# Eight zero products fewer, five weighted buffers, three GpSimd inputs and a new list of steps in a decoder block

**Profiler page.** How to read it: one execution, slowest core, us unless ns; L and a number is a source line. 1 busy time by engine, 2 the same in 40 slices (tenths; PEclk the granted TensorE clock), 3 DMA queues, 4 the chain that set the end, 5 groups by cost and what they waited for, 6 DMA issues and landing times.

```text
span 202.0 us, 4319 instructions; the slowest of 8 cores (199.9 to 202.0 us)
## 1 busy us (share of the span) xinstructions
PE 174.5 (86%) x1512; PEld 132.2 (65%) x1512; DVE 161.4 (80%) x266; ACT 148.4 (73%) x444; POOL 124.1 (61%) x161
## 2 busy tenths in 40 slices
...
GB/s 133 256 311 82 72 237 277 294 336 73 312 0 0 0 129 99 294 34 0 0 3 7 181 109 0 0 0 0 3 0 0 3 2 2 3 3 0 3 0 52
DMA packets 8153, 16.72 MB, mean 83 GB/s; under 512 B 786, under 2 KB 5666, under 8 KB 7620
## 3 DMA queue, kind: packets, MB, share of 16 engines
...
...
## 4 chain that ended last, share of the span: by engine, by line
PE 33%; ACT 24%; POOL 13%; DVE 13%; issue 8%; DMA 7%; POOLq 0%; ACTq 0%; DVEq 0%
ACT d_ps L1281 6%; POOL weighted L1856 6%; POOL u_sb L1832 5%; ACT decay L1281 4%; PE y_ps L899 4%; ACT L1185 4%; DVE state L1439 4%; DMA b_rows<-bc_rows_dram 3%; ACT c_rows L1328 3%; DVE u_ps L1439 3%; PE bank L755 3%; PE u_ps L878 2%; PE bank L804 2%; PE y_ps L1023 2%; PE bank L774 2%
## 5 line engine op out<-in xcount | busy, mean ns | idle before, releaser
L1832 POOL TENSOR_TENSOR u_sb<-dtx,b_rows 128x512 f32<-128x512 f32 x40 | 51.5, 1307 | 12.7 <-DVE b_rows L1416 9.6
L1856 POOL TENSOR_TENSOR weighted<-state,c_rows 128x512 f32<-128x512 f32 x40 | 50.3, 1273 | 5.7 <-PE y_ps L899 4.2
L1281 ACT ACTIVATE d_ps<-dt,negA 128x127 f32<-128x127 f32 x160 | 48.5, 356 | 4.4 <-DVE state L1439 4.1
L1439 DVE TENSOR_TENSOR_SCAN state<-d_ps,u_sb 128x512 f32<-128x512 f32 x40 | 47.8, 1207 | 1.4 <-issue 0.8
L899 PE MATMUL y_ps<-ident,weighted 128*128 128x128 f32 x256 | 38.0, 292 | 4.1 <-POOL weighted L1856 3.7
L899 PEld LDWEIGHTS y_ps<-ident,weighted 128*128 128x128 f32 x256 | 30.8, 150 | 9.1 <-POOL weighted L1856 6.2
L1870 POOL TENSOR_TENSOR ln_rstd<-ln_var,minus_half 128x1 f32<-128x1 f32 x8 | 4.9, 608 | 48.3 <-DVE ln_var L1524 48.3
L1439 DVE TENSOR_TENSOR_SCAN u_ps<-decay,u_ps 128x512 f32<-128x512 f32 x24 | 29.1, 1213 | 3.0 <-PE u_ps L878 2.2
L1281 ACT ACTIVATE decay<-dt,negA 128x127 f32<-128x127 f32 x96 | 30.3, 390 | 0.0
L878 PE MATMUL u_ps<-b_diag,dtxT 128*128 128x256 f32 x96 | 25.4, 391 | 3.4 <-DVE weighted L1453 3.0
L878 PEld LDWEIGHTS u_ps<-b_diag,dtxT 128*128 128x128 f32 x96 | 17.0, 194 | 8.2 <-ACT dtxT L1256 4.6
...
## 6 DMA issues: line engine op xcount, KB each, us to landing
...
```

Source lines behind the costliest of these rows:

```text
L1281: a = nc.scalar.activation(hold(g)[0][:, e, n, 1:], dt[v % 2][:, chunk(s) + e, 1:], ACT.Exp, scale=negA[layer(v)][:, chunk(s) + e, k:k + 1])
L1439: nc.vector.tensor_tensor_scan(into, decays, u, 0.0, ALU.mult, ALU.add).then_inc(scanned, 1)
L1832: nc.gpsimd.tensor_tensor(u_sb[g % INPUTS][:, :, :, :], dtx[v % 2][:, chunk(s):chunk(s) + 2, :].unsqueeze(2).to_broadcast([P, 2, 2, W]), b ...
L1856: nc.gpsimd.tensor_tensor(weighted[g % RING][:, :, :, :], state[:, slot(s), :, :].rearrange("p (e n) l -> p e n l", e=2), c_rows[v % 2][:, ...
```

**Starting point.**

| what | before |
|---|---|
| median time of three runs | 202.99 us (202.89 to 215.94) |
| the profiled execution's own time | 203.74 us |
| its span (slowest core, core 1) | 202.0 us |
| TensorE busy | 174.5 us (86%) |
| VectorE busy | 161.4 us (80%) |
| ScalarE busy | 148.4 us (73%) |
| GpSimd busy | 124.1 us (61%) |
| chain that ended last | TensorE 33%, ScalarE 24%, GpSimd 13%, VectorE 13%, issue 8%, DMA 7% |
| mean granted TensorE clock of that core | 0.978 |

**Reference program.**

```python
for i in range(N_LAYERS):                      # 2
    h = layernorm(x, ln_w[i], ln_b[i])
    h = mamba(h, ...)                          # below
    x = h + x
...
xc, z = split(x @ in_w.T)
xc = silu(causal_conv4(xc))
dt, Bm, Cm = split(xc @ xp_w.T)
dt = softplus(dt @ dtp_w.T + dtp_b)
dA = exp(dt[..., None] * A)
dBu = (dt * xc)[..., None] * Bm[:, :, None, :]
...
h = dA_t * h + dBu_t                           # step by step over the 256 positions
y_t = einsum('bn,bn->b', h, C_t)
y = (ys + xc * Dp) * silu(z)
return y @ out_w.T
...
x = layernorm(x + mamba_layers(x))
x = layernorm(x + cross_attention(x, ctx, mask))
x = layernorm(x + ffn(x))
```

**Change tried.**

`RING` goes from 4 to 5 and `INPUTS` from 4 to 3. The calls of `keep_clock` lose eight of their zero products, six at the start of the first visit, two behind `spread_recip(0)` in the attention. The list of steps is laid out anew: the same steps in another order, in all stages; shown are those around the start of the first visit's scans.

```diff
-RING = 4
+RING = 5
...
-INPUTS = 4
+INPUTS = 3
...
 (turn_x)
                 if v == 0:
-                    keep_clock(y_ps[1], 4)
+                    keep_clock(y_ps[1], 2)
...
 (convolve)
                 if v == 0 and odd:
-                    keep_clock(y_ps[1], 6)
+                    keep_clock(y_ps[1], 4)
...
 (turn_dtx)
                 if v == 0:
                     pe.wait_ge(dt_ready, 1)
-                    keep_clock(u_ps[0], 3)
+                    keep_clock(u_ps[0], 2)
...
                 if v == 0:
-                    keep_clock(u_ps[0], 3)
+                    keep_clock(u_ps[0], 2)
...
 (spread_recip)
-                if t == 0:
-                    keep_clock(y_ps[1], 2)
...
 ORDER = [
-    ("table", 2), ("unit_decay", 0, 0), ("scale_x", 0), ("turn_dtx", 0), ("copy_spread", 0), ("unit_decay", 0, 1),
-    ("b_diagonals", 0), ("unit_input", 0, 1), ("sum_weights", 0), ("unit_decay", 0, 2), ("project_values",),
-    ("unit_input", 0, 2), ("copy_dtxT", 0), ("unit_input", 0, 4), ("copy_keys",), ("unit_input", 0, 0),
-    ("unit_decay", 0, 3), ("unit_input", 0, 5), ("turn_x", 1), ("scan", 0, 0), ("project_z", 0), ("copy_values",),
...
+    ("project_keys",), ("mask_off",), ("table", 2), ("unit_decay", 0, 0), ("scale_x", 0), ("turn_dtx", 0),
+    ("b_diagonals", 0), ("unit_decay", 0, 1), ("copy_spread", 0), ("project_z", 0), ("copy_dtxT", 0),
+    ("unit_input", 0, 1), ("unit_decay", 0, 2), ("unit_input", 0, 2), ("turn_x", 1), ("copy_keys",), ("copy_z", 0),
+    ("unit_input", 0, 0), ("unit_decay", 0, 3), ("project_values",), ("unit_input", 0, 4), ("scan", 0, 0),
```

More of the change, by code:

```diff
@@ L96 @@
 ORDER = [
[L97 to L101, removed]
@@ L107 @@
[L107 to L111, removed]
@@ L112 @@
[L112 to L156, removed]
@@ L157 @@
-    ("unit_input", 2, 10), ("unit_decay", 2, 11), ("project_x", 3, 1), ("scan", 2, 9), ("copy_x", 3, 0),
-    ("unit_input", 2, 12), ("unit_input", 2, 11), ("copy_x", 3, 1), ("scan", 2, 10), ("unit_decay", 2, 12),
-    ("project_z", 3), ("unit_input", 2, 13), ("scan", 2, 11), ("unit_decay", 2, 13), ("unit_input", 2, 15),
-    ("weigh", 2, 8), ("convolve", 3, 0), ("unit_decay", 2, 14), ("scan", 2, 12), ("weigh", 2, 7), ("convolve", 3, 1),
-    ("scan", 2, 13), ("add_unit", 2, 6), ("weigh", 2, 9), ("add_unit", 2, 7), ("table", 9), ("silus", 3),
@@ L167 @@
-    ("copy_dtxT", 3), ("scan", 2, 15), ("carry_over", 3, 0), ("unit_decay", 3, 0), ("unit_input", 3, 1),
-    ("unit_input", 3, 0), ("weigh", 2, 14), ("add_unit", 2, 12), ("unit_decay", 3, 1), ("add_carry", 3, 1),
-    ("scan", 3, 0), ("weigh", 2, 15), ("add_unit", 2, 13), ("add_unit", 2, 14), ("unit_decay", 3, 2), ("scan", 3, 1),
-    ("unit_input", 3, 2), ("add_unit", 2, 15), ("unit_input", 3, 3), ("unit_decay", 3, 3), ("gate", 2),
-    ("add_carry", 3, 2), ("unit_input", 3, 4), ("scan", 3, 2), ("turn_gated", 2), ("copy_gated", 2), ("scan", 3, 3),
@@ L182 @@
-    ("scan", 3, 8), ("add_unit", 3, 6), ("exps", 0, 1), ("add_carry", 3, 9), ("add_carry", 3, 10),
-    ("turn_probs", 0, 0), ("weigh", 3, 7), ("scan", 3, 9), ("unit_decay", 3, 11), ("turn_probs", 0, 1),
-    ("unit_input", 3, 12), ("weigh", 3, 8), ("add_unit", 3, 7), ("copy_probs", 0, 0), ("scan", 3, 10),
-    ("copy_probs", 0, 1), ("add_unit", 3, 8), ("unit_input", 3, 13), ("unit_decay", 3, 12), ("scores", 0, 1),
-    ("scan", 3, 11), ("unit_input", 3, 15), ("unit_decay", 3, 13), ("maximum", 0, 2), ("unit_input", 3, 14),
@@ L187 @@
-    ("maximum", 0, 3), ("add_carry", 3, 12), ("exps", 0, 2), ("add_carry", 3, 13), ("weigh_values", 0, 0),
-    ("add_bias", 0), ("weigh", 3, 11), ("exps", 0, 3), ("add_carry", 3, 15), ("scan", 3, 12), ("weigh", 3, 9),
-    ("turn_probs", 0, 2), ("unit_decay", 3, 14), ("turn_probs", 0, 3), ("scan", 3, 13), ("weigh", 3, 10),
-    ("add_unit", 3, 9), ("copy_probs", 0, 2), ("scan", 3, 14), ("copy_probs", 0, 3), ("weigh", 3, 12),
-    ("add_unit", 3, 10), ("unit_decay", 3, 15), ("scores", 0, 2), ("weigh", 3, 14), ("weigh", 3, 13), ("scan", 3, 15),
@@ L227 @@
[L227 to L228 removed]
+    ("statistics", 0), ("root", 0), ("normalise", 0), ("turn_x", 0), ("copy_hT", 0), ("tap_diagonals", 0),
+    ("project_x", 0, 0), ("project_x", 0, 1), ("more_constants",), ("copy_x", 0, 0), ("clear_values",),
+    ("copy_x", 0, 1), ("negative_A", 0), ("convolve", 0, 0), ("statistics", 1), ("convolve", 0, 1), ("sort_heads",),
@@ new lines @@
+    ("unit_input", 0, 0), ("unit_decay", 0, 3), ("project_values",), ("unit_input", 0, 4), ("scan", 0, 0),
+    ("copy_hT", 1), ("scan", 0, 1), ("copy_values",), ("project_x", 1, 0), ("scan", 0, 2), ("unit_input", 0, 5),
+    ("unit_decay", 0, 4), ("unit_input", 0, 3), ("unit_decay", 0, 5), ("project_x", 1, 1), ("scan", 0, 3),
+    ("weigh", 0, 1), ("mean_weights", 0), ("skip", 0), ("copy_x", 1, 0), ("scan", 0, 4), ("copy_x", 1, 1),
+    ("unit_decay", 0, 6), ("unit_input", 0, 7), ("convolve", 1, 0), ("weigh", 0, 0), ("unit_decay", 0, 7),
@@ new lines @@
+    ("weigh", 0, 2), ("weigh", 0, 3), ("unit_input", 0, 6), ("scan", 0, 5), ("unit_decay", 0, 8), ("weigh", 0, 4),
+    ("add_unit", 0, 0), ("add_unit", 0, 1), ("invert_mean", 0), ("unit_decay", 0, 9), ("scan", 0, 6),
+    ("convolve", 1, 1), ("weigh", 0, 5), ("unit_input", 0, 8), ("scan", 0, 7), ("unit_input", 0, 9),
+    ("quantise_weights", 0, 0), ("table", 3), ("silus", 1), ("project_rows", 1), ("silu_z", 0), ("unit_input", 0, 10),
+    ("scan", 0, 8), ("add_unit", 0, 2), ("copy_rows", 1), ("project_dt", 1), ("unit_input", 0, 12), ("scan", 0, 9),
@@ new lines @@
+    ("turn_rows", 1), ("add_unit", 0, 3), ("table", 4), ("softplus", 1), ("weigh", 0, 6), ("add_unit", 0, 4),
+    ("unit_input", 0, 13), ("add_unit", 0, 5), ("scale_x", 1), ("add_unit", 0, 6), ("unit_input", 0, 11), ("table", 5),
+    ("unit_decay", 0, 10), ("first_exponents", 1), ("weigh", 0, 8), ("weigh", 0, 7), ("b_diagonals", 1),
+    ("unit_input", 0, 14), ("unit_decay", 0, 11), ("scan", 0, 10), ("turn_dtx", 1), ("weigh", 0, 9),
+    ("unit_decay", 0, 12), ("add_unit", 0, 7), ("scan", 0, 11), ("add_unit", 0, 8), ("weigh", 0, 10),
@@ new lines @@
+    ("unit_decay", 0, 13), ("add_unit", 0, 9), ("scan", 0, 12), ("unit_input", 0, 15), ("add_unit", 0, 10),
+    ("unit_decay", 0, 14), ("scan", 0, 13), ("project_z", 1), ("weigh", 0, 12), ("unit_decay", 0, 15),
+    ("weigh", 0, 11), ("scan", 0, 14), ("weigh", 0, 13), ("copy_dtxT", 1), ("first_decays", 1), ("negative_A", 1),
+    ("unit_input", 1, 0), ("scan", 0, 15), ("unit_decay", 1, 0), ("carry_over", 1, 0), ("carry_over", 1, 1),
+    ("add_unit", 0, 11), ("carry_over", 1, 2), ("weigh", 0, 14), ("add_unit", 0, 12), ("unit_decay", 1, 1),
@@ new lines @@
+    ("unit_input", 1, 1), ("add_unit", 0, 13), ("copy_z", 1), ("add_unit", 0, 14), ("scan", 1, 0),
+    ("unit_decay", 1, 2), ("add_carry", 1, 1), ("weigh", 0, 15), ("scan", 1, 1), ("unit_decay", 1, 3),
+    ("unit_input", 1, 2), ("add_unit", 0, 15), ("weigh", 1, 0), ("unit_input", 1, 3), ("unit_decay", 1, 4),
+    ("gate", 0), ("add_carry", 1, 2), ("unit_input", 1, 4), ("scan", 1, 2), ("turn_gated", 0), ("skip", 1),
+    ("copy_gated", 0), ("unit_input", 1, 5), ("scan", 1, 3), ("unit_decay", 1, 5), ("project_out", 0),
@@ new lines @@
+    ("add_carry", 1, 4), ("add_carry", 1, 5), ("scan", 1, 4), ("unit_decay", 1, 6), ("weigh", 1, 1),
+    ("unit_input", 1, 6), ("add_out", 0), ("unit_decay", 1, 7), ("unit_input", 1, 7), ("statistics", 2),
+    ("add_unit", 1, 0), ("add_unit", 1, 1), ("weigh", 1, 3), ("unit_decay", 1, 8), ("root", 2), ("scan", 1, 5),
+    ("unit_input", 1, 8), ("weigh", 1, 2), ("normalise", 2), ("scan", 1, 6), ("turn_x", 2), ("add_carry", 1, 7),
+    ("add_unit", 1, 2), ("weigh", 1, 4), ("copy_hT", 2), ("scan", 1, 7), ("add_unit", 1, 3), ("unit_decay", 1, 9),
@@ new lines @@
+    ("project_x", 2, 0), ("weigh", 1, 5), ("quantise_weights", 0, 1), ("unit_decay", 1, 10), ("project_x", 2, 1),
+    ("add_unit", 1, 4), ("copy_x", 2, 0), ("unit_input", 1, 9), ("copy_x", 2, 1), ("add_unit", 1, 5), ("weigh", 1, 6),
+    ("unit_decay", 1, 11), ("convolve", 2, 0), ("scan", 1, 8), ("add_carry", 1, 9), ("unit_input", 1, 10),
+    ("convolve", 2, 1), ("weigh", 1, 8), ("quantise_weights", 0, 2), ("unit_input", 1, 11), ("table", 6), ("silus", 2),
+    ("add_carry", 1, 10), ("carry_over", 1, 3), ("project_rows", 2), ("unit_input", 1, 12), ("scan", 1, 9),
@@ new lines @@
+    ("silu_z", 1), ("add_unit", 1, 6), ("copy_rows", 2), ("scan", 1, 10), ("unit_input", 1, 13), ("project_dt", 2),
+    ("scan", 1, 11), ("turn_rows", 2), ("project_z", 2), ("add_carry", 1, 12), ("table", 7), ("softplus", 2),
+    ("unit_input", 1, 15), ("weigh", 1, 11), ("weigh", 1, 7), ("b_diagonals", 2), ("table", 8), ("unit_decay", 1, 12),
+    ("scale_x", 2), ("add_carry", 1, 13), ("add_unit", 1, 7), ("add_carry", 1, 15), ("weigh", 1, 9),
+    ("unit_decay", 1, 13), ("scan", 1, 12), ("add_unit", 1, 8), ("turn_dtx", 2), ("weigh", 1, 10),
@@ new lines @@
```

(50 more changed lines are left out.)

91 lines of the change are left out of this document (38 added, 53 removed).

**After the run.** New time over old: 0.9928, so faster.

Over 20 timed runs each, the median was 204.06 us for the kernel before and 203.45 us for the changed one; the comparison of the two leaves out the executions that were disturbed or over 1.5% above the fastest of their kernel, 7 of the changed kernel's 20 and among them its profiled one (203.92 us, where the fastest took 200.76), and gives a ratio of 0.9928 with a 95% interval of 0.9903 to 0.9953. The change makes the kernel 0.7% faster, some 1.5 us. In the profiled execution the slowest core took 202.2 us (before: 203.74 us for the execution, 202.0 us for its slowest core).

What follows compares the result with a forecast made beforehand. VectorE was taken to bound the kernel from 32 us on, through the scans, with TensorE leading the tail. Terms 0.5 + 0.7 + 0.5 + 0.3 = 2.0 us took 202.99 to 201.0 us, range 198.3 to 203.6 us in 8 of 10 cases.

Steps and rivals of the forecast that it cites:

- VectorE bounds the kernel from 32 us on, so what counts is when the scans start.: Through the scans VectorE is the limit, busy 16.86 of 17.00 us in one stage; scan start, its idle time and tail count.
- First projection 0.5 us earlier: At the start, with two of four zero products gone, the first projection begins up to 0.8 us earlier; 0.5 us counted.
- The other four zero products at the start, counted as nothing: Four more zero products removed at the start lie beside waits for ScalarE, so nothing was counted for them.
- dtxT copied earlier, 0.7 us: Before the scans, dtxT's copy moves behind one GpSimd unit's decays instead of two, up to 1.2 us earlier; 0.7 us counted.
- Tail 0.5 us: In the tail, where TensorE leads, the reciprocal's two zero products take 0.60 us; removing them counted as 0.5 us.
- Buffers and the middle 0.3 us: Through the scans, a fifth weighted buffer, a third instead of fourth input buffer and the middle's new order together gain 0.3 us.
- That a fifth buffer would save some waits of GpSimd: In the scans, a fifth weighted buffer can remove part of GpSimd's 4.2 us waiting for TensorE to release one.
- The way to the other side, late inputs with three buffers and a falling clock: In the scans, a dozen inputs come 0.3 us late each and TensorE's clock falls in one more stage: 206 us.

**Why the prediction was partly right.**

The main cause of the measured outcome: the new list, which pays only with the fifth weighted buffer, and the fewer zero products take 1.4 us out of the time up to the first scan and 1.4 us out of the last of the four passes over a tile (visits) on the mean core. From the way into the second visit to the third 1.2 us are given back, mostly because the slower cores there wait for B and C rows, whose 16 KB store stands behind 1.7 MB of weight loads in its queue. The time is that of the slowest core: the mean core won 2.3 us and the slowest 1.6 us (means of 13 and 23 executions). With those loads issued later the changed kernel's ratio to the kernel before fell from 0.9928 (0.9903 to 0.9953) to 0.9854 (0.98 to 0.9909), and its slowest core from 200.9 to 199.6 us.

- The direction was right, the size a little too large: forecast was 2.0 us or 1.0%, measured 0.7% (0.5 to 1.0%). That the mean core won about the 2.0 us of the sum is in part luck: a middle that was counted as 0.3 us won 1.8 us in the first and the last visit and gave 1.2 us back between them.
- "VectorE bounds the kernel from 32 us on, so what counts is when the scans start." This is the step that failed. It holds on an undisturbed core (28.70 of 29.00 us busy between 49 and 78 us). On the slowest core of the trace of the changed kernel VectorE was busy 23.85 us there: it waited 2.0 us for an input that needs the B rows, 0.8 us for the C rows, and 2.2 us for an output projection of the delayed TensorE. Before, the B rows came in time: they landed 2.2 us or more ahead of the second visit's second scan, the first that needs them, which followed the first scan by 1.1 to 1.2 us on every core. Once the scans came 1.4 to 1.8 us earlier and the rows did not (issue of their load at a mean of 45.9 us before, 46.0 us after), two cores of eight waited, with 2.2 and 3.2 us from scan to scan, and the C rows held up a third. The slack of a transfer is no part of VectorE's busy time, and the prediction had no term for it.
- The same step took 15.31 of 18.00 us as VectorE's share of the stage from 108 to 126 us. That was one core, the slowest; another had 17.05 us there before, and 17.83 us after.
- First projection 0.5 us earlier: it began 0.51 us behind its ready input (hT) on the mean core before and 0.05 us behind it after, so the term was right. (Its mean start went from 8.9 to 8.2 us; the other 0.2 us lie ahead of hT.) With the zero products back the first scan came 0.75 us later, 0.3 us of it from a later hT; but by the end of the second visit nothing of it was left, and the kernel's ratio was 0.9908 (0.9873 to 0.9942), no worse.
- The other four zero products at the start, counted as nothing: with all eight back the first scan began 2.51 us behind the start of dtxT's copy on every core, and 2.08 us behind it on seven of eight without them. So they are not quite free there, but by the time nothing of it can be seen.
- dtxT copied earlier, 0.7 us: with the new list and the old zero products the first scan began at a mean of 25.47 us and not at 26.16 us, which is 0.7 us. Counted from the first projection on, it is 0.6 us (16.7 against 17.3 us). This agrees, as far as one trace of each can say. Not in the prediction was that VectorE no longer computes a constant of the attention ahead of the first norm's statistics: on core 0 they start at 3.98 us before and at 3.50 us after.
- Tail 0.5 us: measured 0.3 us between the two kernels, and 0.4 us when the two products were put back.
- Buffers and the middle 0.3 us: this term was mis-sized on both sides. The last visit alone won 1.4 us (28.92 to 27.50 us from its first scan to its last), though its last gate then stands 0.3 us further behind. On core 0 VectorE's idle time in that visit fell from 1.28 to 0.35 us; one wait of 0.44 us for GpSimd's root in the last norm is now filled with a product. Against it stand 0.7 us on the way into the second visit, 0.3 us in it and 0.2 us in the third; with the loads moved behind the rows, 0.3 us on the way in and the 0.2 us in the third visit were still there, and the second visit itself took 26.35 us, 0.4 us less than before.
- That a fifth buffer would save some waits of GpSimd was true and worth nothing by itself: with five weighted and three input buffers in the old list the ratio was 1.0008 (0.998 to 1.0036). Its worth is that the list may put VectorE's product ahead of GpSimd's older one. With four, VectorE waited 2.9 us once and the new list took 1.0132 (1.0069 to 1.0194) of the time before.
- The way to the other side, late inputs with three buffers and a falling clock: in the old list GpSimd's waits for a freed input grew from 2.3 to 5.0 us on core 2, without effect on the time. The granted clock went the other way on most cores: between 49 and 78 us it was 0.94 on six of eight before, and 1.00 on six of eight after. Where it did fall in the changed kernel, it fell behind the wait for the rows: on core 4 TensorE idled 4.08 us before 56.80 us and the stage from 49 to 78 us has a mean granted clock of 0.88; with the rows early it is 1.00 on the same core. The higher clock goes with the new list: with the zero products put back it was 1.00 on all eight cores, and with the two buffer counts alone in the old list 0.94 to 0.97 on seven of them.

For the store that took 7.9 us for 16 KB, the Trainium skill, page "DMA: Bandwidth & Descriptors", section "Queues, rings and completion order", says that each transfer engine consumes a ring's descriptors in order (a ring is its list of pieces of the transfers in one queue). The traces agree: in both kernels the store landed 0.15 to 0.23 us behind the last of the loads ahead of it, on every core; behind the loads the store took 3.9 to 8.0 us before and 4.9 to 8.0 us after, and ahead of them 1.4 to 2.5 us. For the clock, the page "TensorE: Matmul & The Clock Gate" of the Trainium skill, Part 1, says that the throttled state is the default and activity releases it; the row of 0.88 behind the idle stretch agrees.

Open: how much of the last visit's gain is the order and how much the buffers. With RING 4 that visit took 28.2 us, between 28.9 us before and 27.5 us changed; no run had the new list with four weighted buffers and the product that waited (unit 7's) in its old place, and none had it with five weighted and four input buffers.
